# Cross-attention layer on one core: first and last stages rebuilt around the same loop of batches

### What is the reference?

```python
xs = layernorm(state, ln_gamma, ln_beta)
xc = layernorm(context, ln_gamma, ln_beta)
q = split_heads(xs @ Wq + bq)      # 16 heads of 64
k = split_heads(xc @ Wk + bk)
v = split_heads(xc @ Wv + bv)
scores = jnp.einsum('bhqd,bhkd->bhqk', q, k) * scale
attn = jax.nn.softmax(scores, axis=-1)
o = jnp.einsum('bhqk,bhkd->bhqd', attn, v)
out = o.transpose(0, 2, 1, 3).reshape(B, S, N_HEADS * D_ATT) @ Wo + bo
return out + state
```

### What does the change do?

First stage: the groups no longer overlap (the last has 416 rows, and its keys are projected with 416 columns instead of 512). In the opening, loads, normalisation, weight splitting, turning and value projection are taken tile by tile, the first values go through the four chunks of the weight in turn, and 14 transposes of the identity stand behind the first turned tile. The split x of batch 0 goes to the memory that `o_s` holds later, instead of that of the context's halves. The x of batch 1 is loaded at the end of the first stage and turned by 16 TensorE transposes in batch 0. Batch 1 takes its first four pairs by head, as later batches do with three. On TensorE the last batch is an iteration of the loop. Behind the loop, the two halves of the last batch's values use other banks, and the output projection of three tiles' first half stands ahead of the last two pairs' values.

```diff
-    STEP = (ROWS - GROUP) // (GROUPS - 1)
-    assert STEP * (GROUPS - 1) + GROUP == ROWS and STEP <= GROUP
     RT = GROUP // P
+    LAST = ROWS - GROUP * (GROUPS - 1)
+    TAIL = LAST - P * (RT - 1)
+    assert 0 < TAIL <= P
...
+        with ExitStack() as first_use:
+            spare = sb(first_use, "spare", [P, 2, PAIRS, S])
+        o_s = sb(whole, "o_s", [P, 2, PAIRS, S], F32R)
+        x0_s = o_s[:, 0].rearrange("p (i c) s -> p i c s", i=2)
...
+def x_parts(g, b):
+
+    return g["x0_s"] if type(b) is int and b == 0 else g["x_s"]
+
+
 def x_round(nc, dve, g, b, chunks):
     for c in chunks:
         dve.wait_ge(g["xT_ready"], g["DC"] * b + c + 1)
-        nc.vector.tensor_copy(g["x_s"][:, 0, c, :], g["x_in"][:, c, :]).then_inc(g["x_rounded"], 1)
+        nc.vector.tensor_copy(x_parts(g, b)[:, 0, c, :], g["x_in"][:, c, :]).then_inc(g["x_rounded"], 1)
...
-        w_raw = sb(st, "w_raw", [P, 2, H])
-        c_n = sb(st, "c_n", [P, RT, D])
-        c_T = sb(st, "c_T", [P, 2, DC, P])
-        k_st = sb(st, "k_st", [P, 2, GROUP])
-        v_st = sb(st, "v_st", [P, 2, H])
+        spare = g["spare"]
+        w_raw = spare[:, 0, 0:4].rearrange("p (a b) s -> p a (b s)", a=2)
+        c_n = spare[:, 0, 4:8]
+        c_T = spare[:, 1, 0:2].rearrange("p a (c k) -> p a c k", c=DC)
+        k_st = spare[:, 1, 2:4]
+        v_st = spare[:, 1, 4:8].rearrange("p (a b) s -> p a (b s)", a=2)
...
-        ROUND_ACT = [0, 1] + list(range(DC, EARLY))
-        SPLIT_POOL = [1, 3, DC + 1, DC + 3]
+        WARM = 14
+        ROUND_ACT = list(range(EARLY))
+        SPLIT_POOL = [DC + 1, DC + 3]
...
-            for dst, src in ((gam, g["gamma"]), (bet, g["beta"]), (bq_c, bq), (bk_c, bk)):
+            load_weight(0)
+            for dst, src in ((gam, g["gamma"]), (bet, g["beta"])):
                 sp.dma_start(dst[:, :], src).then_inc(consts_loaded, 16)
-            for t in range(1, RT):
-                load_context(t * P, t)
-            for n in range(EARLY):
+            load_weight(1)
+            load_context(P, 1)
+            load_weight(2)
+            load_weight(3)
+            load_context(2 * P, 2)
+            load_context(3 * P, 3)
+            for dst, src in ((bq_c, bq), (bk_c, bk)):
+                sp.dma_start(dst[:, :], src).then_inc(biases_loaded, 16)
+            for n in range(DC, EARLY - 2):
...
             def group(r, first, last):
-                if not last:
-                    next_rows = [offset(sp, r * STEP + STEP + t * P) for t in range(RT)]
-                    for t in range(RT):
-                        sp.wait_ge(c_transposed, RT * r + t + 1)
-                        load_context(next_rows[t], t)
+                next_rows = [offset(sp, r * GROUP + GROUP + t * P) for t in range(RT)]
+                for t in range(RT):
+                    sp.wait_ge(c_transposed, RT * r + t + 1)
+                    load_context(next_rows[t], t, TAIL if last and t == RT - 1 else P)
...
+            for n in range(EARLY - 2, EARLY):
+                load_weight(n)
             group(0, True, False)
-            with sp.Fori(1, GROUPS - 1) as r:
+            with sp.Fori(1, GROUPS - 2) as r:
                 group(r, False, False)
+            group(GROUPS - 2, False, True)
+            def load_second_x():
+
+                sp.wait_ge(g["x_split_v"], DC // 2)
+                sp.wait_ge(g["x_split_g"], DC // 2)
+                rows = g["x"].rearrange("b s d -> (b s) d")[g["S"]:2 * g["S"], :]
+                for q in range(4):
+                    sp.dma_start(g["x_in"][q * 32:(q + 1) * 32, :, :],
+                                 rows[q * P:(q + 1) * P, :].rearrange("(t i) d -> i t d", i=32)).then_inc(g["x_loaded"], 16)
+
             sp.wait_ge(w_split_v, len(chunks) - len(SPLIT_POOL))
             sp.dma_start(g["x_in"][:, :, :], g["x"].rearrange("b s d -> (b s) d")[0:g["S"], :].rearrange("(t p) d -> p t d", p=P)).then_inc(g["x_loaded"], 16)
             for s in range(2):
                 sp.wait_ge(k_stored[s], 16 * (PAIRS // 2))
             load_keys(sp, g, 0)
+            load_second_x()
             for s in range(2):
...
-            def rstd_of(r):
-
-                pool.wait_ge(c_aggregated, RT * (r + 1))
-                pool.tensor_tensor(var_eps[:, :], mv[:, :, 1], eps_c[:, 0:RT], ALU.add).then_inc(c_var_eps, 1)
-                pool.wait_ge(c_var_eps, r + 1)
-                pool.tensor_tensor(rstd[:, :], var_eps[:, :], minus_half[:, 0:RT], ALU.pow).then_inc(c_rstd_done, 1)
-
-            rstd_of(0)
+            def rstd_of(r, tiles):
+
+                done = RT * r + tiles[-1] + 1
+                part, n = slice(tiles[0], tiles[-1] + 1), len(tiles)
+                pool.wait_ge(c_aggregated, done)
+                pool.tensor_tensor(var_eps[:, part], mv[:, part, 1], eps_c[:, 0:n], ALU.add).then_inc(c_var_eps, n)
+                pool.wait_ge(c_var_eps, done)
+                pool.tensor_tensor(rstd[:, part], var_eps[:, part], minus_half[:, 0:n], ALU.pow).then_inc(c_rstd_done, n)
+
+            rstd_of(0, [0])
+            rstd_of(0, [1])
+            rstd_of(0, [2, 3])
+            pool.wait_ge(c_rstd_done, RT)
+            pool.wait_ge(c_normed, 2)
+            for t in (2, 3):
+                pool.tensor_scalar(c_n[:, t, :], c_n[:, t, :], mv[:, t, 0:1], rstd[:, t:t + 1],
+                                   ALU.subtract, ALU.mult).then_inc(c_normed, 1)
             for n in SPLIT_POOL:
...
-
-            dve.wait_ge(consts_loaded, 64)
-            nc.vector.tensor_scalar(bk_8[:, :], bk_c[:, :], K_SCALE, None, ALU.mult).then_inc(bk_scaled, 1)
-            statistics(0)
-            normalise(0)
-            weight_low(0)
-            round_weight(3)
-            round_weight(2)
-            split_context(0, 0)
-            weight_low(2)
-            for t in range(1, RT):
-                split_context(0, t)
-            for n in range(DC, EARLY, 2):
-                weight_low(n)
-            dve.wait_ge(bv_loaded, 16)
...
+            statistics(0, [0])
+            normalise(0, [0])
+            weight_low(0)
+            split_context(0, 0)
+            weight_low(1)
+            statistics(0, [1])
+            weight_low(2)
+            normalise(0, [1])
+            weight_low(3)
+            statistics(0, [2, 3])
+            split_context(0, 1)
+            dve.wait_ge(biases_loaded, 32)
+            nc.vector.tensor_scalar(bk_8[:, :], bk_c[:, :], K_SCALE, None, ALU.mult).then_inc(bk_scaled, 1)
+            weight_low(DC)
+            dve.wait_ge(bv_loaded, 16)
+            add_bias(0, 0, True)
+            split_context(0, 2)
+            split_context(0, 3)
+            weight_low(DC + 2)
+            add_bias(0, 1, True)
+
             def group(r, first, last):
-                add_bias(r, 0, first)
+                if not first:
+                    add_bias(r, 0, first)
...
+                    add_bias(r, 2, first)
...
                 for t in range(RT):
+                    if first and t == RT - 1:
+                        add_bias(r, t, first)
...
                     elif t == 2:
-                        dve.wait_ge(k_projected, PAIRS * GROUPS)
-                        dve.wait_ge(v_projected, 2 * RT * r + 2 * RT - 2)
-                        x_round_first(nc, dve, g, early, g["x0_rounded"])
-                        x_low_first(dve, g, range(DC // 2, DC), early, g["x0_rounded"], None)
-                    if t < RT - 1:
+                        x_round(nc, dve, g, 0, range(DC))
+                        x_low(dve, g, 0, range(DC // 2, DC), g["x_split_v"])
+                    if t < RT - 1 and not first:
                         add_bias(r, t + 1, first)
 
-            early, late = slice(0, GROUP - P), slice(GROUP - P, GROUP)
...
             group(GROUPS - 1, False, True)
-            dve.wait_ge(v_projected, 2 * RT * GROUPS)
-            x_round_first(nc, dve, g, late, g["x_rounded"])
-            x_low_first(dve, g, range(DC // 2, DC), late, g["x_rounded"], g["x_split_v"])
...
-            round_weight(1)
-            act.wait_ge(consts_loaded, 64)
+            act.wait_ge(consts_loaded, 32)
+            evacuate_transposed(0, 0)
+            for n in range(1, DC):
+                round_weight(n)
+            evacuate_transposed(0, 1)
+            round_weight(DC)
+            round_weight(DC + 1)
+            evacuate_transposed(0, 2)
+            evacuate_transposed(0, 3)
             act.wait_ge(bk_scaled, 1)
-            for t in range(RT):
-                evacuate_transposed(0, t)
-            for n in range(DC, EARLY):
-                round_weight(n)
...
             def group(r, first, last):
-                rows = [offset(act, r * STEP + t * P) for t in range(RT)]
-                if not first:
-
-                    act.wait_ge(v_stored[1], 16 * (RT // 2) * r)
+                rows = [offset(act, r * GROUP + t * P) for t in range(RT)]
                 store_values(r, rows, 0)
+                if first:
+                    for n in range(DC + 2, EARLY):
```

(244 more changed lines are left out.)

71 lines of the change are left out of this document (30 added, 41 removed).

### What does the profiler show before the change?

The page is one execution under the profiler, slowest core; times in us unless marked ns, Lnnn a source line. Parts: engine busy times, 40 slices in busy tenths (PEclk is TensorE's granted clock), DMA queues, the critical chain, the costliest instruction groups (busy, mean ns, idle before and its releaser), DMA issues.

```text
span 2140.9 us, 62966 instructions
## 1 busy us (share of the span) xinstructions
PE 2093.2 (98%) x23696; PEld 1751.3 (82%) x23696; DVE 1285.8 (60%) x2733; ACT 1020.9 (48%) x4735; POOL 683.0 (32%) x795
## 2 busy tenths in 40 slices
PE   6999979999999999999999999999999999999998
PEld 5888768888888888888888888888888888888877
DVE  7333465566666666666666666666666666666642
ACT  3222254555554555555545555555455554455542
POOL 2000133333333333333333333333333333333321
PEclk9999989999999999999999999999999999999999
DMA  7333333333444433433433434444334334334311
GB/s 251 123 113 127 115 76 94 95 99 92 103 108 108 101 100 100 106 95 97 108 86 100 103 90 104 106 108 103 100 100 104 99 94 108 93 93 108 88 55 55
DMA packets 187224, 219.64 MB, mean 103 GB/s; under 512 B 51633, under 2 KB 115121, under 8 KB 187185
## 3 DMA queue, kind: packets, MB, share of 16 engines
q1 hardware_dynamic: 178544, 198.13, 36.3%
q10 hardware_dynamic: 8640, 20.98, 2.5%
HBM read 132.00 MB, written 54.53 MB: 87 GB/s over the span
## 4 chain that ended last, share of the span: by engine, by line
PE 85%; DVE 1%; issue 1%; ACT 0%; SPq 0%; DMA 0%; POOL 0%; ACTq 0%; DVEq 0%
PE bank L38 22%; PE bank L40 21%; PE bank L39 21%; PE bank L1045 9%; PE bank L1023 8%; PE bank L1006 3%; ACT prob L937 0%; SPq L684 0%; DMA x_in<-in_x 0%; DVE x_stats L130 0%; DVE x_n L786 0%; DVE x_in L793 0%; POOL prob L754 0%; DVE o_s L839 0%; DMA x_n<-x_in 0%
## 5 line engine op out<-in xcount | busy, mean ns | idle before, releaser
L754 POOL TENSOR_TENSOR prob<-prob,recip 128x308 f32<-128x308 f32 x512 | 385.1, 762 | 1118.1 <-DVE recip L832 1111.1
L937 ACT ACTIVATE prob<-bank,neg_max 128x77 f32<-128x77 f32 x2048 | 632.3, 335 | 213.1 <-DVE neg_max L815 213.0
L924 ACT ACTIVATE q_s<-bank,bq_c 128x512 f32<-128x512 f32 x256 | 176.1, 688 | 692.7 <-PE bank L40 670.0
L937 ACT ACTIVATION_READ_ACCUMULATOR prob<-bank,neg_max 128x1 f32 x2048 | 440.4, 215 | 0.0
L38 PE MATMUL bank<-wo_s,o_s 128*128 128x512 f32 x1024 | 421.8, 412 | 0.0
L38 PE MATMUL bank<-x_s,wq_s 128*128 128x512 f32 x1024 | 410.2, 401 | 8.3 <-POOL x_s L169 6.4
L815 DVE TENSOR_REDUCE neg_max<-bank 128x4 f32<-128x308 f32 x512 | 232.3, 474 | 297.5 <-PE bank L1023 267.6
L39 PE MATMUL bank<-x_s,wq_s 128*128 128x512 f32 x1024 | 402.1, 393 | 0.0
L40 PE MATMUL bank<-x_s,wq_s 128*128 128x512 f32 x1024 | 401.3, 392 | 0.0
L40 PE MATMUL bank<-wo_s,o_s 128*128 128x512 f32 x1024 | 400.4, 391 | 0.0
L39 PE MATMUL bank<-wo_s,o_s 128*128 128x512 f32 x1024 | 400.0, 391 | 0.0
(11 more groups left out here) (84 smaller groups left out, 2175.7 us busy)
## 6 DMA issues: line engine op xcount, KB each, us to landing
v_r<-v_scratch SPq DMA_DIRECT2D x128, 256.0 KB
x_bo<-in_x SPq DMA_DIRECT2D x32, 1024.0 KB, 5.8
out<-o_out SPq DMA_DIRECT2D x128, 256.0 KB, 2.1
x_in<-in_x SPq DMA_DIRECT2D x124, 256.0 KB, 4.4
x_n<-x_in SPq DMA_DIRECT2D x496, 64.0 KB, 2.0
v_scratch<-v_st ACTq DMA_DIRECT2D x20, 512.0 KB, 3.7
k_scratch<-k_st ACTq DMA_DIRECT2D x40, 256.0 KB, 2.0
k_in<-k_scratch SPq DMA_DIRECT2D x32, 308.0 KB, 3.2
```

What stands on the lines that cost most here:

```text
L754: pool.tensor_tensor(pr, pr, rc[:, :, None].to_broadcast([P, 4, KEYS]), ALU.mult).then_inc(probs_ready, 1)
L924: nc.scalar.activation(q_s[:, p % 2, :].rearrange("d (t q i) -> d q t i", t=QT, q=QUADS), ps_proj[p % 2][:, :].rearrange("d (q t i) -> d q ...
L937: last = nc.scalar.activation(prob[:, p % 2, t, a, 0:KEYS], ps_s[h][:, n * KEYS:(n + 1) * KEYS], ACT.Exp, bias=neg_max[:, p % 2, t, a:a + ...
```

### How long did it take before?

| | before |
|---|---|
| median of 3 runs | 2141.55 us (2140.06 to 2143.27) |
| profiled execution, its own time | 2142.77 us |
| its span in the profile | 2140.9 us |
| PE busy | 2093.2 us (98%) |
| DVE busy | 1285.8 us (60%) |
| ACT busy | 1020.9 us (48%) |
| POOL busy | 683.0 us (32%) |
| mean granted TensorE clock | 0.994 |
| chain that ended last | PE 85% |

### Faster or slower?

New time over old: 0.9877, so faster.

The changed kernel takes 2115.19 us, against 2140.98 us for the kernel before in the same comparison: ratio 0.9877, 95% interval 0.9866 to 0.9889, so 26 us or 1.2% less.

A forecast was written before the change was run, and what follows sets the result against it. TensorE, busy for 98% of the span, was taken to bound the kernel almost everywhere, with gains at the two ends. Terms 5 + 4.3 + 2 + 9 + 5 + 4 = 29 us gave 2112 us, range 2100 to 2127 us.

The forecast's parts named there:

- the half clock: Batches 0 and 1: most of a stretch at granted clock 0.57, 18 matmuls in 6 us instead of 4.3, would go.
- Opening, taken tile by tile: Start of the kernel: half of TensorE's 10.8 us wait for the first normalised context rows comes back, about 5 us.
- Keys of the last group: Last group of the first stage: 96 columns fewer in 96 matmuls, all on the path, 4.3 us.
- First x in memory of its own: Join of the stages: x of batch 0 no longer waits for the last context matmuls, about 2 us.
- Batches 0 and 1: 6.4 us wait and most slow-clock time go, transposes use idle time, by-head pairs fill some; ScalarE limits batch 0; 9 us.
- Last batch in the loop: Last batch: the 3.16 us gap and slow matmuls behind it go; some may return at the new exit; 5 us.
- End: Behind the last batch: output of the first half fills the gap of 3.55 us, counted as 4 us.

### Why the prediction held in the sum and missed in its middle

The forecast was 2112 us, 29 us gained, between 2100 and 2127; the kernel takes 2115.2. The total hides one large miss and gains elsewhere that outweigh most of it.

- **Main cause.** The time was gained at the two ends. By the starts of the same matmuls, 8.0 us come from the opening, 5.6 from the rest of the first stage, 0.5 from batches 0 and 1, 7.2 from the last batch and 6.0 from behind it. The largest part, the last 13 us, is TensorE hardly waiting for its own code any more: between the last loop round and the end the instruction queue brings 4 packets of code instead of 9, gaps of 8.3 us in all (3.16 and 3.55 us the longest) have shrunk to one of 0.95 us, and the half clock behind them is gone. With the last batch alone written out behind the loop again the kernel took 2126.5 us, 11.3 more, with gaps of 2.36, 1.36 and 3.17 us back; with the old order of the end alone it took 2120.2 us, 5.0 more. All these gaps but one of 0.83 us end 1.1 to 1.6 us behind the end of a 16 KB packet of code.
- **Opening, taken tile by tile: 5 us forecast, 8.0 measured.** The mechanism was right and the size too small. The wait for the first context rows fell from 10.8 to 6.1 us, as forecast, but the weights' splits were taken in turn with the tiles too, so the first projection starts 9.6 us sooner. The 14 transposes of the identity have no part in it: without them the first group ended 0.4 us sooner. Which of the other reordered steps counts most was not separated.
- **Keys of the last group: 4.3 us forecast, 3.8 measured**, as 22.6 less 18.7 us.
- **First x in memory of its own, so that it need not wait for the last context matmuls: 2 us forecast.** TensorE reaches the first queries 1.8 us sooner by it, and then waits 3.6 us at the join, where it waited 0.3 before. This wait was not in the sum. With the load of the second x behind the last store of values, that store landed in 1.9 instead of 4.5 us and the join came 0.9 us sooner, while SyncE's issue of the load, 1.8 us, came to stand ahead of the join instead. So the load beside the last store made 2.6 of the 3.6 us.
- **Batches 0 and 1: 9 us forecast, 0.5 measured from the first queries, 3.6 from the join. This step failed, and twice.** The 9 us were to come from a wait of 6.4 us for the split x of batch 1, from the half clock behind it, and from by-head pairs in batch 1, with batch 0 held near its length by ScalarE. First, batch 0 did stay near its length (43.1, then 40.9 us), but not by ScalarE. With almost all work on the second x left out, and ScalarE's work as it was, batch 0 took 29.1 instead of 40.9 us, about 5 us of it by a full clock. The second x's preparation held it: 2.5 us of statistics and 1.9 of normalising on VectorE ahead of the first maxima, 2.45 us of turning on TensorE, and the casts in the middle of the batch. The change took away the small DMAs at the end of the batch, but put a wait of 3.3 us and the turning at its front, where the forecast had the turning in idle time. Taking the second x one pair later brought the first maximum forward by 3.3 us, but batch 2 came 2.6 us later: the wait for the normalised x grew to 5.3 us. Second, the half clock was forecast to go with the wait in front of it. The granted clock was 0.87 instead of 0.90 in batch 0 and 0.94 instead of 0.96 in batch 1. TensorE still pauses there (3.6, 3.3 and 2.6 us), but the pauses alone do not fix the clock: without the identity transposes, with the same code and pauses in these batches, it was 0.91 and 1.00. What decides between the two is open. The price in batch 1 is 2.7 us: the same code took 57.0 us at full clock and 59.7 at 0.94.
- **Last batch in the loop: 5 us forecast, 7.2 measured.** Right in where the time was, though no reason for the gap was given: it is a wait for code. The 5 us allowed for a part to come back at the new exit, and it did not.
- **End: 4 us forecast, 6.0 measured.** The output projection of the first half was forecast to fill the gap of 3.55 us. That mechanism is wrong, and the size near by luck. With the old order put back the gap was 4.05 us long and opened 2.3 us after the last probabilities were ready, after 198 of 384 small matmuls, with a packet of code in it. The changed kernel has its 36 large matmuls (12 sets) between 288 and 96 small ones, but its gap, 0.95 us, opens ahead of them, so they did not fill it. What shortened it is that the packet came earlier against the matmuls; why it did is open. A load of 1 MB stands beside the packet, which starts 0.6 us after the load is issued in the changed kernel and 4.4 us after it with the old order, so code held up by data is possible, but not tested. The half clock behind the gap went too.

Undoing each of the two parts cost 11.3 and 5.0 us, together more than the 13.2 us that the stretch gained: they overlap, as the last batch in the loop also shortened what stands behind it by 3.8 us.

The Trainium skill, "Runtime: NRT & Kernel Launch", section "Instruction fetch mechanics", says that each engine refills a small memory of instructions in blocks of 16 KiB, that TensorE's holds 2048 of them, and that the cost is mostly hidden. The packets here are 16 KB, and one round of the loop has 712 matmuls and about as many weight loads, so it would fit, which agrees with no packet in 28 rounds. That the cost is hidden does not hold here: gaps of 1.36 to 4.05 us open in rows of small matmuls and end just behind a packet, and the measurement decides.

### What carries over to other kernels?

Price the code itself: in a row of small matmuls executed for the first time TensorE can outrun the loading of its instructions, so keep last iterations in the loop (worth 11.3 us here). Where a gap has no visible cause, compare its end with the packets of the instruction queue, and look for a large load beside them. Work taken off a DMA chain is not free when it goes to engines that take their work in order; count it at its new place. And do not count on a removed wait to give back its half clock: here it came back in one kernel and not in another with the same code at that place.

### What was not expected of the hardware?

VectorE's casts of the second x take 4.10 us in batch 0. Below the casts, GpSimd at the same time, then the durations of this cast over the whole run (minimum, median, maximum in ns), after and before:

```profile
274.08 4.10 DVE L171 CAST x_s<-x_in 128x512 fp32r<-128x512 f32 x4
```
```profile
275.00 2.90 POOL L179 TENSOR_TENSOR x_s<-x_in,x_s 128x512 fp32r<-128x512 f32 x2
```
```profile
L171 DVE CAST x_s<-x_in x124: 396/421/1514, 274.1 to 2011.5; 128x512 fp32r<-128x512 f32 x124
```
```profile
L162 DVE CAST x_s<-x_in x124: 414/420/428, 294.0 to 2025.7; 128x512 fp32r<-128x512 f32 x124
```

While GpSimd's two subtractions run, two casts take 1.5 us each instead of 0.42, and a third, beside a division, 0.93 us. In the kernel before the casts stood ahead of the pair's reciprocals, so GpSimd had probabilities to divide first and started its subtractions only behind the casts. The change puts the casts of the second x behind the reciprocals, where GpSimd is soon free for them, and the four casts, in VectorE's row ahead of the next maxima, became 2.7 us longer than 4 x 0.34 us of pitch. The Trainium skill, "SBUF — State Buffer", section "SBUF: two separate sides", says that a VectorE copy in a two-port mode and a GpSimd instruction take a shared pair of ports in turn, each for a whole instruction. The trace agrees: each long cast ends 0.3 us after the GpSimd instruction beside it. A kernel with the subtractions later was not tried.
